# A decoder layer on eight cores: scans in place in PSUM, weights staged in turn, B rows spread by TensorE

## The diff under test

- A unit that VectorE weighs is scanned in place: the scan writes over its decays in PSUM, and the weighting reads them there. After it VectorE clears the first columns of the buffer again (`clear_edge`), and ScalarE's next decays into that buffer wait for this. For visits 0 and 2 the last column is copied to `last`, from which the next visit's carry is computed.
- The slots of these units in `state` are never written by scans; one of the two FFN weights is staged there at a time. w1 is quantised in visit 0, w2 is loaded once w1 is done, and its sum, mean and three passes come after the last scan.
- In visits 0 and 3 the first four of the eight B rows are spread over the partitions by TensorE (a matmul with a broadcast column of the identity) and copied to `b_rows` by VectorE; DMA brings the other four.
- ORDER is laid out anew throughout.

```diff
+SPREAD = (0, 3)
-WEIGHED_BY_DVE = (9, 11, 13, 15)
+WEIGHED_BY_DVE = ((9, 11, 13, 15), (9, 11, 13, 15), (9, 11, 13, 15), (9, 11, 13, 15))
...
+    ("project_values",), ("copy_keys",), ("unit_input", 0, 5), ("unit_decay", 0, 3), ("mean_weights", 0), ("skip", 0),
+    ("invert_mean", 0), ("quantise_weights", 0, 0), ("unit_decay", 0, 4), ("project_x", 1, 0), ("project_x", 1, 1),
+    ("copy_values",), ("quantise_weights", 0, 1), ("weigh", 0, 0), ("copy_x", 1, 0), ("unit_input", 0, 2),
+    ("copy_x", 1, 1), ("unit_decay", 0, 5), ("unit_input", 0, 4), ("scan", 0, 2), ("weigh", 0, 1), ("convolve", 1, 0),
...
+    ("weigh", 2, 13), ("first_decays", 3), ("unit_decay", 2, 14), ("carry_over", 3, 0), ("clear_edge", 2, 11),
+    ("scale_x", 3), ("unit_input", 2, 15), ("add_unit", 2, 12), ("add_unit", 2, 13), ("clear_edge", 2, 13),
+    ("copy_spread", 3), ("unit_decay", 2, 15), ("turn_dtx", 3), ("scan", 2, 14), ("carry_over", 3, 1),
+    ("copy_dtxT", 3), ("scan", 2, 15), ("weigh", 2, 14), ("unit_decay", 3, 0), ("unit_input", 3, 0), ("weigh", 2, 15),
...
 
     first_decay = sb("first_decay", [P, PAIRS_N, KE, 2])
     carry = sb("carry", [P, PAIRS_N, KE, 2])
+    last = sb("last", [P, UNITS_N // 2, 4])
     decay = [sb(f"decay{k}", [P, 2, 2, W]) for k in range(DECAYS)]
     state = sb("state", [P, UNITS_N, 2 * 2, W])
     u_sb = [sb(f"u_sb{k}", [P, 2, 2, W]) for k in range(2)]
...
     ctxT = early[:, 2 * KD * D:3 * KD * D].rearrange("p (k l) -> p k l", k=KD)
     mask = early[:, 3 * KD * D:4 * KD * D].bitcast(I32)
     state_words = state[:, :, :, :].rearrange("p s c l -> p (s c l)")
-    w = [state_words[:, (2 * k + 1) * W_FFN:(2 * k + 2) * W_FFN] for k in range(2)]
+    staged = state_words[:, 3 * W_FFN:4 * W_FFN]
 
     wq_wo = sb("wq_wo", [P, 2, KD, D])
     rows = sb("rows", [P, 3, D])
...
 
     def dve_weighs(g):
 
-        return g // UNITS_N * len(WEIGHED_BY_DVE) + sum(s < g % UNITS_N for s in WEIGHED_BY_DVE)
+        return sum(UNITS_N * v + s < g for v in range(VISITS) for s in WEIGHED_BY_DVE[v])
+
+    def in_place(g):
+
+        return g % UNITS_N in WEIGHED_BY_DVE[g // UNITS_N]
+
+    def turned_over(v, q):
+
+        return in_place(UNITS_N * v + q * QUARTER + 1)
+
+    def kept(v, q):
+
+        return sum(t < v or s < (q + 1) * QUARTER for t in range(0, v + 1, TILES) for s in WEIGHED_BY_DVE[t])
 
     def pool_weighs(g):
 
...
                 sp.dma_start(w_mix[k][:, :], d["w_mix"][k]).then_inc(w_mix_loaded[k], 16)
                 sp.dma_start(dtw[k][:, :], d["dtw"][k]).then_inc(w_mix_loaded[k], 16)
 
+            def load_ffn(k):
+                sp.dma_start(staged.rearrange("p (k h) -> p k h", k=(KD, KH)[k]),
+                             d[("ffn_w1", "ffn_w2")[k]].rearrange("(k p) h -> p k h", p=P)).then_inc(ffn_loaded[k], 16)
+
             def load_x(t):
                 sp.dma_start(x[:, t, :], d["x"][t * P:(t + 1) * P, :]).then_inc(x_loaded[t], 16)
 
...
                 sp.dma_start(d["bc_rows"][v], low_rows[XB:XR, :]).then_inc(rows_stored, 16)
                 sp.wait_ge(rows_stored, 16 * v + 16)
                 after(sp, own_input_ready, UNITS_N // 2 * (v - 1))
-                sp.dma_start(b_rows[v % 2][:, :, :],
-                             d["bc_rows"][v][HALF_N:N].unsqueeze(0).to_broadcast([P, HALF_N, W])).then_inc(b_rows_loaded, 16)
+                first = HALF_N // 2 if v in SPREAD else 0
+                sp.dma_start(b_rows[v % 2][:, first:, :],
+                             d["bc_rows"][v][HALF_N + first:N].unsqueeze(0).to_broadcast([P, HALF_N - first, W])
+                             ).then_inc(b_rows_loaded, 16)
                 after(sp, weigh_done, pool_weighs(max(0, UNITS_N * (v - 1))))
                 after(sp, dve_weigh_done, dve_weighs(max(0, UNITS_N * (v - 1))))
                 if v == 1:
...
 
                     sp.wait_ge(conv_ready, 2 * TILES)
                     sp.dma_start(conv_diag[:, :, :], d["tap_diag"]).then_inc(tap_diag_loaded, 16)
+                    sp.wait_ge(wq_ready, 1)
+                    load_ffn(1)
                 if v == VISITS - 1:
 
                     sp.wait_ge(conv_ready, 2 * VISITS)
...
                 if v == 0:
                     keep_clock(y_ps[1], 2)
 
+            def spread_rows(v):
+
+                pe.wait_ge(rows_ready, v + 1)
+                if v:
+                    pe.wait_ge(zs_ready, v + 1)
+                for n in range(HALF_N // 2):
+                    row = XB + HALF_N + n
+                    mm = pe.matmul(spread_bank(v)[:, n * W:(n + 1) * W],
+                                   ident[XB:XB + N, row:row + 1].to_broadcast([N, P]), low_rows[XB:XB + N, :],
+                                   start=True, stop=True)
+                mm.then_inc(rows_spread, 1)
+
             def turn_rows(v):
 
                 pe.wait_ge(rows_ready, v + 1)
...
                     pe.wait_ge(z_copied, v + 1)
                 else:
                     pe.wait_ge(zs_ready, v + 1)
+                    pe.wait_ge(spread_copied, len(SPREAD))
                 for e in range(KE):
                     pe.matmul(y_ps[v % 2][:, e * P:(e + 1) * P], xc[v % 2][:, e, :], skip_diag[layer(v)][:, e, :],
                               start=(e == 0), stop=False, skip_group_check=True)
...
                 if v + 1 < VISITS:
                     keep_clock(y_ps[v % 2], 3)
 
-            def mean_weights():
-
-                pe.wait_ge(w_abs_ready, 2)
-                pe.wait_ge(k_copied, 1)
-                pe.matmul(y_ps[1][:, 0:2], ones[:, :], abs_sum[:, :], start=True, stop=True).then_inc(sum_ready, 1)
+            def mean_weights(k):
+
+                pe.wait_ge(w_abs_ready, k + 1)
+                if k == 0:
+                    pe.wait_ge(k_copied, 1)
+                    into = y_ps[1]
+                else:
+                    pe.wait_ge(scanned, UNITS_N * VISITS)
+                    pe.wait_ge(dve_weigh_done, dve_weighs(UNITS_N * VISITS))
+                    into = mean_bank
+                pe.matmul(into[:, 0:1], ones[:, :], abs_sum[:, k:k + 1], start=True, stop=True).then_inc(sum_ready, 1)
 
             def project_keys():
 
...
                 g = UNITS_N * v + s
                 if s == 0:
                     act.wait_ge(dt_ready, v + 1)
-                    act.wait_ge(negA_ready, layer(v) + 1)
+                    act.wait_ge(negA_ready, 2 * layer(v) + 2)
                 if g == 1:
                     act.wait_ge(edges_zeroed, 1)
-                after(act, scanned, g - 2 * DECAYS + 1)
+                before = g - 2 * DECAYS
+                if before >= 0 and in_place(before):
+                    act.wait_ge(edge_cleared, dve_weighs(before) + 1)
+                else:
+                    after(act, scanned, before + 1)
                 for e in range(2):
                     for n in range(2):
                         k = 2 * pair(s) + n
...
                                         bank[0][:, W:W + HALF_N].unsqueeze(2).to_broadcast([P, HALF_N, P]),
                                         ALU.mult).then_inc(b_diag_ready, 1)
 
+            def copy_spread(v):
+
+                after(ve, own_input_ready, UNITS_N // 2 * (v - 1))
+                ve.wait_ge(rows_spread, SPREAD.index(v) + 1)
+                nc.vector.tensor_copy(b_rows[v % 2][:, 0:HALF_N // 2, :].rearrange("p n l -> p (n l)"),
+                                      spread_bank(v)[:, :]).then_inc(spread_copied, 1)
+
             def scale_x(v):
 
                 ve.wait_ge(dt_ready, v + 1)
...
                         ve.wait_ge(own_input_ready, g // 2 + 1)
                     u = u_sb[g // 2 % 2][:, :, :, :].rearrange("p e n l -> p (e n l)")
                 ve.wait_ge(decay_ready, g + 1)
-                nc.vector.tensor_tensor_scan(state[:, slot(s), :, :].rearrange("p c l -> p (c l)"),
-                                             (decay if on_pe(s) else d_ps)[g // 2 % DECAYS][:, :, :, :].rearrange("p e n l -> p (e n l)"),
-                                             u, 0.0, ALU.mult, ALU.add).then_inc(scanned, 1)
+                decays = (decay if on_pe(s) else d_ps)[g // 2 % DECAYS][:, :, :, :].rearrange("p e n l -> p (e n l)")
+                into = decays if in_place(g) else state[:, slot(s), :, :].rearrange("p c l -> p (c l)")
+                nc.vector.tensor_tensor_scan(into, decays, u, 0.0, ALU.mult, ALU.add).then_inc(scanned, 1)
 
             def weigh(v, s):
 
-                if s not in WEIGHED_BY_DVE:
+                g = UNITS_N * v + s
+                if not in_place(g):
                     return
-                g = UNITS_N * v + s
-                if s == WEIGHED_BY_DVE[0]:
+                scans = d_ps[g // 2 % DECAYS]
+                ve.wait_ge(scanned, g + 1)
+                if tile(v) == 0:
+                    nc.vector.tensor_copy(last[:, slot(s) - UNITS_N // 2, :],
+                                          scans[:, :, :, W - 1].rearrange("p e n -> p (e n)")).then_inc(last_kept, 1)
+                if s == WEIGHED_BY_DVE[v][0]:
```

(76 more changed lines are left out.)

260 lines of the change are left out of this document (119 added, 141 removed).

## The computation

```python
def mamba(x, ...):                      # twice, over 2 tiles of 128 tokens
    xc, z = split(x @ in_w.T)           # 512 channels each
    xc = silu(causal_conv4(xc) + cb)
    dt, B, C = split(xc @ xp_w.T)       # rank 16, 16 states, 16 states
    dt = softplus(dt @ dtp_w.T + dtp_b)
    dA = exp(dt[..., None] * A)         # 512 channels x 16 states
    dBu = (dt * xc)[..., None] * B
    h[t] = dA[t] * h[t-1] + dBu[t]      # the scan
    y = einsum(h, C) + xc * D
    return (y * silu(z)) @ out_w.T

def ffn(x):
    def weight_quant(w):
        s = 1 / clip(mean(abs(w)), 1e-5)
        return clip(round(w * s), -1, 1) / s
    h = act_quant(x) @ weight_quant(w1).T      # 256 -> 1024
    h = silu(depthwise_conv3(h))
    return act_quant(h) @ weight_quant(w2).T   # 1024 -> 256

x = layernorm(x + layernorm(two mamba layers of x))
x = layernorm(x + cross_attention(x, ctx, mask))   # 16 heads
x = layernorm(x + ffn(x))
```

## Where the time went without the edit

| | |
|---|---|
| time before, median of 3 (range) | 229.58 us (228.5 to 229.97) |
| span of the profiled execution | 227.2 us on core 7 (cores 224.6 to 227.2) |
| time of the profiled execution itself | no separate figure; the three runs above were timed without it |
| PE, DVE, ACT, POOL busy | 86%, 75%, 67%, 58% |
| POOL busy 54 to 75, 75 to 95, 95 to 118 us | 20.27 of 21, 18.44 of 20, 20.64 of 23 us |
| POOL busy 118 to 134 us | 11.06 of 16 us |
| DVE busy 22 to 40 us | 15.18 of 18 us |
| DVE busy 170 to 190, 190 to 210 us | 13.72 and 13.20 of 20 us |
| DVE copy of 128x512 from PSUM | 0.67 us mean |

### One profiled run, no edit

How to read it: one execution, slowest core, us unless ns; L and a number is a source line. 1 busy time by engine, 2 the same in 40 slices (tenths; PEclk the granted TensorE clock), 3 DMA queues, 4 the chain that set the end, 5 groups by cost and what they waited for, 6 DMA issues and landing times.

```text
span 227.2 us, 3911 instructions; the slowest of 8 cores (224.6 to 227.2 us)
## 1 busy us (share of the span) xinstructions
PE 195.1 (86%) x1318; PEld 148.6 (65%) x1318; DVE 169.6 (75%) x258; ACT 151.6 (67%) x446; POOL 131.3 (58%) x152
## 2 busy tenths in 40 slices
PE   2999977799879998999997779899999989779880
PEld 0675776668757887777895667766667636557640
DVE  1108869995999858999895858999947298378955
ACT  2375856899927897997899379399565169361500
POOL 6800055869999998879996679989921100000002
PEclk9999999769999999999999999999999999999997
DMA  5997599939000000710000291000000000000001
GB/s 70 274 284 243 82 219 293 307 75 372 25 0 3 0 0 7 229 48 0 3 0 0 58 322 45 0 0 3 0 0 3 0 0 4 1 0 3 0 0 46
DMA packets 7463, 17.14 MB, mean 75 GB/s; under 512 B 866, under 2 KB 4850, under 8 KB 6804
## 3 DMA queue, kind: packets, MB, share of 16 engines
q1 hardware_dynamic: 7444, 16.91, 25.9%
HBM read 16.58 MB, written 0.33 MB: 74 GB/s over the span
## 4 chain that ended last, share of the span: by engine, by line
PE 40%; ACT 25%; DVE 11%; POOL 11%; issue 8%; DMA 3%; POOLq 0%; ACTq 0%; DVEq 0%
ACT d_ps L1174 6%; ACT decay L1174 5%; POOL weighted L1743 5%; DVE state L1348 4%; PE y_ps L653 4%; ACT c_rows L1220 4%; PE y_ps L799 4%; POOL u_sb L1719 4%; PE u_ps L778 3%; DMA b_rows<-bc_rows_dram 3%; PE u_ps L653 2%; PE y_ps L710 2%; PE y_ps L918 2%; ACT L1110 2%; PE bank L827 2%
## 5 line engine op out<-in xcount | busy, mean ns | idle before, releaser
L1743 POOL TENSOR_TENSOR weighted<-state,c_rows 128x512 f32<-128x512 f32 x48 | 62.3, 1313 | 9.3 <-PE y_ps L799 7.4
L1719 POOL TENSOR_TENSOR u_sb<-dtx,b_rows 128x512 f32<-128x512 f32 x32 | 45.0, 1414 | 23.5 <-DMA b_rows<-bc_rows_dram 20.1
L1348 DVE TENSOR_TENSOR_SCAN state<-decay,u_ps 128x512 f32<-128x512 f32 x32 | 38.5, 1204 | 7.4 <-PE u_ps L785 3.4
L1174 ACT ACTIVATE d_ps<-dt,negA 128x127 f32<-128x127 f32 x128 | 39.4, 358 | 4.4 <-DVE state L1348 4.4
L1174 ACT ACTIVATE decay<-dt,negA 128x127 f32<-128x127 f32 x128 | 40.5, 392 | 1.7 <-DVE state L1348 1.7
L1348 DVE TENSOR_TENSOR_SCAN state<-d_ps,u_sb 128x512 f32<-128x512 f32 x32 | 38.6, 1207 | 3.9 <-POOL u_sb L1731 2.3
L799 PE MATMUL y_ps<-ident,weighted 128*128 128x128 f32 x256 | 36.4, 279 | 3.2 <-POOL weighted L1743 2.8
L778 PE MATMUL u_ps<-b_diag,dtxT 128*128 128x256 f32 x128 | 34.6, 400 | 2.5 <-ACT dtxT L1154 1.6
L1757 POOL TENSOR_TENSOR ln_rstd<-ln_var,minus_half 128x1 f32<-128x1 f32 x8 | 4.9, 607 | 53.6 <-DVE ln_var L1425 53.6
L799 PEld LDWEIGHTS y_ps<-ident,weighted 128*128 128x128 f32 x256 | 29.6, 144 | 8.7 <-POOL weighted L1743 4.8
L778 PEld LDWEIGHTS u_ps<-b_diag,dtxT 128*128 128x128 f32 x128 | 23.9, 199 | 7.2 <-ACT dtxT L1154 1.9
(11 more groups left out here) (243 smaller groups left out, 351.4 us busy)
## 6 DMA issues: line engine op xcount, KB each, us to landing
c_rows<-bc_rows_dram SPq DMA_DIRECT2D x4, 1024.0 KB, 9.1
state<-in_ffn_w SPq DMA_DIRECT2D x2, 1024.0 KB, 13.8
b_rows<-bc_rows_dram SPq DMA_DIRECT2D x4, 512.0 KB, 6.2
w_mix<-in_w_mix SPq DMA_DIRECT2D x2, 674.0 KB
w_out<-in_w_out SPq DMA_DIRECT2D x2, 512.0 KB, 15.7
conv_diag<-in_tap_diag SPq DMA_DIRECT2D x1, 1024.0 KB, 10.9
conv_diag<-in_ffn_diag SPq DMA_DIRECT2D x1, 768.0 KB, 11.4
w_in<-in_w_in SPq DMA_DIRECT2D x1, 522.0 KB, 13.1
```

The source lines that it names most:

```text
L1174: a = nc.scalar.activation((decay if on_pe(s) else d_ps)[g // 2 % DECAYS][:, e, n, 1:], dt[v % 2][:, chunk(s) + e, 1:], ACT.Exp, scale=neg ...
L1348: nc.vector.tensor_tensor_scan(state[:, slot(s), :, :].rearrange("p c l -> p (c l)"), (decay if on_pe(s) else d_ps)[g // 2 % DECAYS][:, :, ...
L1719: nc.gpsimd.tensor_tensor(u_sb[g % 2][:, :, :, :], dtx[v % 2][:, chunk(s):chunk(s) + 2, :].unsqueeze(2).to_broadcast([P, 2, 2, W]), b_rows ...
L1743: nc.gpsimd.tensor_tensor(weighted[g % RING][:, :, :, :], state[:, slot(s), :, :].rearrange("p (e n) l -> p e n l", e=2), c_rows[v % 2][:, ...
```

## Forecast, written ahead of the run

It took GpSimd as busiest of the scan engines between 54 and 118 us, with late starts in visits 0 and 3 mattering around it. 229.6 - 4 - 4.5 - 1.5 + 1 + 3 = 223.6 us, range 218.5 to 229.0.

## Timing with the edit

Change in run time: -4.0%.

The kernel after took 219.99 us (median of five executions, 219.43 to 221.12 us in four of them) against 229.29 us before (228.50 to 229.97) in the same comparison: a ratio of 0.9604, 95% interval 0.9571 to 0.9637, so 4.0% faster. The fifth execution took 247.9 us, with four cores at a mean clock of 0.82 to 0.87, and executions like it, in which cores of a die show such a clock, count in no ratio or range of this document. The profiled execution itself took 219.43 us, and its span is 217.6 us.

The account below looks back on a forecast made before the run.

Parts of the forecast that it names:

- VectorE's weightings come near 0.7 us: VectorE's 16 weightings, averaging 1.10 us, near 0.69 with state read from PSUM: 6 us of VectorE time, 1.5 counted.
- Visit 0: 4.5 us from B rows and w2 together: Start of visit 0: GpSimd's wait for B rows shortened and half the weight work off VectorE, a gain of 4.5 us.
- Visit 3: 4 us of the 7.8 us of store and broadcast: Visit 3's chain of waits: TensorE's spreading and a copy, some 2 us, free up to 6 us, 4 counted.
- the forecast's own remark that units of visit 2 fill part of the gap: Visit 3: units of visit 2 already fill part of the gap, so 4 of up to 6 us were counted.
- w2's sum and passes cost 3 us in the tail: Tail, 165 to 205 us: w2's reduction and three passes add 7 us on VectorE, 3 counted as cost.
- Cleared edges and kept columns: 1 us: On VectorE, 14 cleared edges, eight kept columns and two copies cost about 4 us, of which 1 on the path.
- The way to the other side, 234 us: Decay buffers held by scans delay ScalarE: 7 us, w2's tail 7 us; about 234 us; slower by over 1%: 0.10.

## Looking back

### Why the prediction was right on the direction and the range, and which steps were off

The forecast was 223.6 us, in a range of 218.5 to 229.0; the kernel took 219.99, 3.6 us less. The gain was 9.3 us where 6.0 were forecast.

**The main cause** of the measured gain is twofold: VectorE's weightings no longer read two operands from SBUF, and w2's load, sum and passes were taken out of visit 0. With VectorE's units scanned into SBUF again the kernel took 224.5 to 226.3 us; on core 0 of this kernel and of the kernel after, with like clocks, 4.0 us were lost, where the fastest cores' spans before and after differ by 8.3 (224.6 and 216.3). With w2's load and work put back into visit 0 it took 225.4 and 225.8 us. The two don't simply add up, and the new order has a share too (below). In both cases VectorE and GpSimd hold each other up over SBUF; w2's passes do more than half of their harm on the slowest cores through TensorE's clock.

The stretches below are told by gates: gate 1 to 4 is the one `gated` instruction of VectorE at the end of each visit.

- *VectorE's weightings come near 0.7 us; 1.5 us of the saving count.* The mechanism was right: 683 ns against 1100. The size was too small, 4.0 us for 1.5. With the scans in SBUF a weighting that began inside a GpSimd instruction took 1.3 to 1.8 us, and GpSimd's products took 1387 ns instead of 1286, so both engines lost; between gates 1 and 2 alone this was 2.4 us. The Trainium skill, in "SBUF — State Buffer", section "Who interferes with whom", states that a VectorE instruction with two SBUF inputs contends with a GpSimd one that reads SBUF, and that one with at most one SBUF input, outside VectorE's 2-port modes, doesn't. The traces agree: 660 to 1842 ns with two operands in SBUF, 664 to 692 with one in PSUM.
- *Visit 0: 4.5 us from B rows and w2 together.* Gate 1 came 5.6 us earlier on the slowest cores. Spreading the B rows by TensorE was no part of it: without the spreading of visit 0 the kernel took 218.8 to 220.5 us. That the rows came earlier was a part, through w2: with its load at the start the store ahead of the broadcasts landed after 3.5 to 5.5 us (3.7 to 6.4 before), and 1.4 us with it moved. In the kernel before, late rows put GpSimd's first products inside VectorE's passes over the weights (2.17 and 2.29 us instead of 1.23 and 1.28), and these cores reached gate 1 at 66.7 to 67.9 us, the others at 65.1 to 65.5.

  w2's work on VectorE, put back, cost four cores about 1 to 2 us and the slowest 6. What the forecast didn't see is how it costs: on the slowest cores two passes ran beside GpSimd's weightings and took 2.2 and 2.3 us instead of 1.2 and 1.3, TensorE idled for 4.0 us, and its granted clock went to 0.50 (1.2 GHz) for about 10 us; of the 5.8 us between these and the fastest cores about 2.1 are the longer passes and 3.7 the clock. This rests on one core that had the same long passes and eight matmuls on zeros in the wait, and whose clock didn't fall. The time of a kernel on eight cores is that of the slowest.

  The kernel before already showed it: ahead of the same matmuls cores 1 and 7 idled 2.60 us and core 3 2.02 us, and these three were at the lower clock for 7 us between 42 and 50 us, while the five that idled 0.64 to 1.61 us were not; all three, and the core that idled 1.61 us, are among those whose rows came late; in the kernel after no core idled there for more than 1.06 us. With the new order alone the wait was 2.7 to 4.5 us; seven cores fell in it or behind it, and one that waited 3.3 us only ahead of it. "TensorE: Matmul & The Clock Gate", section "What's actually happening", of the Trainium skill says of that clock that "the default state is throttled, and activity releases the throttle"; on this trace the fall set in within the idle 4.0 us, and on the cores that idled 1.38 us it didn't come.
- *Visit 3: 4 us of the 7.8 us of store and broadcast.* Wrong: close to nothing. This is the step that failed outright. The DMA stood on the chain of waits, but from gate 2 to gate 4 the kernel takes 66.4 us with the spreading and 65.8 without it on cores whose clock stayed up (67.0 to 67.1 on those where it fell; 66.6 on most cores before), and GpSimd's first product starts 1.60 us ahead of gate 3 with it and 1.5 to 2.8 us without. The kernel before could have shown it: on the core whose chain was read GpSimd waited 0.59 us for these rows, on three others 0.49 to 1.57 us, and on four not at all, and all eight took the same 33.8 us from gate 2 to gate 3, with 0.6 us at most in the stretch behind it. The scans of units 14 and 15 of visit 2 and a weighting run while the rows come; the forecast's own remark that units of visit 2 fill part of the gap should have been priced at all of it.
- *w2's sum and passes cost 3 us in the tail.* Wrong, on the safe side: 0.2 us at most. The sum of 2.27 us and the passes of 3.8 us fell into waits of VectorE of 2.20 and 3.75 us. The table before had shown 13 us of idle time there.
- *Cleared edges and kept columns: 1 us.* Not measured by themselves. They took 0.06 and 0.15 us each. From gate 2 to 3 the kernel after is 0.7 us slower than with scans in SBUF, which may be the price of decays that wait for the clearing.
- *The way to the other side, 234 us.* Didn't happen: ScalarE's decays waited 1.8 us in all for the clearing.
- *The new order: no term of its own.* With the order alone four cores took 156.7 us from gate 1 to the end, against 159.3 on most cores before and 155.1 to 155.4 after. So behind gate 1 it is worth up to 2.6 of some 4.1 us.

The errors partly cancelled, and that the time came within 3.6 us of the forecast is in part luck: the spreading of visit 3 and the tail's price were counted for more than they are, the contention, the clock and the order for less.

What stays open is the order's share ahead of gate 1. The new order alone was 1% slower than the kernel before, because gate 1 came 2.6 to 5.0 us later, with a fall of the clock on every core in visit 0; what it gives there once w2 has gone was not isolated.

### What to carry to other kernels

Where VectorE and GpSimd both run element-wise work all the time, put one operand of VectorE's in PSUM: compare the mean with the minimum of a group to see what contention costs. Before moving work on an engine, look whether its length pushes TensorE into a gap of some microseconds on any core, and read the clocks of all cores, since the slowest sets the time. And a DMA on the chain of waits is worth only what no other ready work can fill: look how long the engine behind it really waits, on every core. Work moved into idle stretches of matching length cost almost nothing here, and moving a weight's work later moved its load out of the way of other transfers.

### What the runs showed of the hardware

- The same program has five stretches, of which the four behind gate 1 repeat within 0.1 us on most cores, and the first, from the start to gate 1, differs between cores by up to 5.9 us. With w2 early, falls of TensorE's clock made 3.7 us of the large spread there and longer passes of VectorE about 2.1.
- The falls with w2 early lasted from about 43.5 to 53.7 us on two cores and from about 44 to 47 us on two others, all at a wait in the same place of the program. The spans of these cores were some 6 us and 3 to 4 us longer than the fastest. The length of the wait alone didn't decide: a core fell behind 2.02 us in the kernel before; one that waited 2.27 us behind eight matmuls on zeros didn't, nor did one behind 3.31 us with the new order alone; and with the scans in SBUF all eight cores waited 2.0 us between 51 and 57 us and two fell behind it.
- A weighting with both operands in SBUF also delays GpSimd: with the scans in SBUF a product that started at 65.30 us, 0.02 us after VectorE's weighting, took 1.79 us instead of 1.27, and the weighting its usual 0.68.
- When the C rows arrive earlier on a core, that core can be the slower one: GpSimd then starts inside VectorE's passes (2.18 and 2.29 us instead of 1.23 and 1.28), and TensorE's wait behind them grows from 1.38 to 4.01 us.
- A 16 KB store to DRAM landed after 1.4 us on the eight cores of the kernel after and after 3.5 to 5.5 us with one more load of 1 MB issued at the start.
